# Two groups of the last batch taken out of its loop, epilogues moved between them, and the PSUM clear moved to ScalarE

**Profiler page.** How to read it: one execution, slowest core, us unless ns; L and a number is a source line. 1 busy time by engine, 2 the same in 40 slices (tenths; PEclk the granted TensorE clock), 3 DMA queues, 4 the chain that set the end, 5 groups by cost and what they waited for, 6 DMA issues and landing times.

```text
span 1215.5 us, 20227 instructions
## 1 busy us (share of the span) xinstructions
PE 1079.1 (89%) x5929; PEld 861.3 (71%) x5930; DVE 685.8 (56%) x1433; ACT 571.3 (47%) x915; POOL 111.9 (9%) x222
## 2 busy tenths in 40 slices
PE   6978898899857318999999999999999999999995
PEld 5755465565422117888889998889999999888894
DVE  6776164465272434557566445777445544576864
ACT  2227989878859413343342333444333233344541
POOL 0000001022041330001001000101000100010101
PEclk9999999999988659999999999999999999999998
DMA  9830000111022333325325222535222422253330
GB/s 304 301 135 1 0 35 1 70 70 70 0 88 86 131 123 124 102 71 186 103 69 184 69 69 69 199 111 173 83 87 69 164 69 69 77 192 133 130 122 23
DMA packets 79513, 126.51 MB, mean 104 GB/s; under 512 B 7766, under 2 KB 40662, under 8 KB 79474
## 3 DMA queue, kind: packets, MB, share of 16 engines
q1 hardware_dynamic: 68433, 99.92, 24.9%
q0 software_dynamic: 8336, 26.01, 5.8%
q10 hardware_dynamic: 2704, 0.10, 0.2%
HBM read 91.62 MB, written 37.90 MB: 107 GB/s over the span
## 4 chain that ended last, share of the span: by engine, by line
PE 57%; issue 3%; DVE 2%; DMA 1%; ACT 0%; POOL 0%; DVEq 0%; SPq 0%; ACTq 0%; POOLq 0%
PE PS L1325 29%; PE PS L1374 26%; PE PS L1313 1%; DMA xin<-dispatched 1%; DVE hh L1015 1%; DVE xl L1035 0%; ACT relu_out L625 0%; POOL out_dram L478 0%; DVE y_out L1058 0%; DVE y_out L1045 0%; DMA dispatched<-x_all,slot_idx 0%; DVE w2l L1006 0%; PE PS L1340 0%; POOL dispatched L467 0%; DVE hx L1029 0%
## 5 line engine op out<-in xcount | busy, mean ns | idle before, releaser
L625 ACT ACTIVATE relu_out<-PS,b1T 128x512 f32<-128x512 f32 (+1 forms) x256 | 137.4, 580 | 433.9 <-PE PS L1325 366.6
L561 ACT ACTIVATE h_ring<-featT,txtT 128x512 f32<-128x512 f32 x400 | 246.5, 708 | 37.4 <-PE PS L1251 26.3
L1325 PE MATMUL PS<-xh,w1h 128*128 (+2 forms) x704 | 234.9, 334 | 10.4 <-DVE xl L1035 5.2
L1325 PE MATMUL PS<-xh,w1l 128*128 (+2 forms) x704 | 234.1, 333 | 0.0
L1325 PE MATMUL PS<-xl,w1h 128*128 (+2 forms) x704 | 233.7, 332 | 0.0
L1015 DVE CAST hh<-relu_out 128x512 fp32r<-128x512 f32 x192 | 82.2, 428 | 252.2 <-ACT relu_out L625 252.2
L1374 PE MATMUL PS<-w2h,hh 128*128 128x512 f32 x506 | 203.1, 401 | 0.0
L1374 PE MATMUL PS<-w2l,hh 128*128 128x512 f32 x506 | 197.9, 391 | 0.0
L1374 PE MATMUL PS<-w2h,hl 128*128 128x512 f32 x506 | 197.6, 391 | 0.0
L1325 PEld LDWEIGHTS PS<-xh,w1h 128*128 128x128 f32 x704 | 133.5, 190 | 21.3 <-issue 14.0
L1325 PEld LDWEIGHTS PS<-xl,w1h 128*128 128x128 f32 x704 | 133.6, 190 | 6.7
(11 more groups left out here) (190 smaller groups left out, 1142.1 us busy)
## 6 DMA issues: line engine op xcount, KB each, us to landing
w1s<-in_L_ffn_w_dram SPq DMA_DIRECT2D x64, 512.0 KB, 4.4
w2s<-in_L_ffn_w_dram SPq DMA_DIRECT2D x64, 512.0 KB, 3.6
dispatched<-blank POOLq DMA_DIRECT2D x1, 10320.0 KB, 33.6
xin<-dispatched SPq DMA_DIRECT2D x7, 1290.0 KB, 7.8
x_all<-in_x_dram SPq DMA_DIRECT2D x8, 1024.0 KB, 15.9
out_dram<-x_all SPq DMA_DIRECT2D x8, 1024.0 KB, 4.8
b2wide<-in_L_ffn_b_dram SPq DMA_DIRECT2D x8, 256.0 KB, 8.2
xin<-dispatched SPq DMA_DIRECT2D x5, 258.0 KB, 5.0
```

The lines of the kernel that those rows point to most:

```text
L561: ins = act.activation(h_ring[:, t, c, :], featT[bb % 2][:, c, :], ACT.Tanh, bias=txtT[:, c, bb, ds(g * G + t, 1)])
L625: ins = act.activation(relu_out[:, f, cols], src, ACT.Relu, bias=b1T[:, ds(j * QF + f, 1)])
L1325: ins = pe.matmul(dst, wt[k][:, c, f * P:(f + 1) * P], xt[:, ds(e % 2, 1), c, a:z].rearrange("p k n -> p (k n)"), start=(c == 0 and m == 0 ...
```

**Timings so far.**

| what | us |
|---|---|
| median of 3 runs | 1220.44 (1220.01 to 1220.45) |
| profiled execution, its own time | 1217.24 |
| its span | 1215.5 |
| PE busy | 1079.1 (89%) |
| DVE busy | 685.8 (56%) |
| ACT busy | 571.3 (47%) |
| POOL busy | 111.9 (9%) |

**Computes.**

```python
# x: (8, 512, 512) fp32, ctx: (8, 77, 512), q_masks: (8, 77) with up to 20 keys at one
def xattn(features, textual_features, q_masks):      # features = layernorm(x)
    h = tanh((textual_features @ Ws)[:, None, :, :] + (features @ W)[:, :, None, :] + b)
    rho = einsum('bftd,d->bft', h, w[:, 0])
    rho = rho + (1.0 - q_masks)[:, None, :] * -1e30
    att = softmax(rho, axis=-1)
    txt_h = einsum('bft,btd->bfd', att, textual_features)
    w_s = tanh(txt_h @ Wcw.T + bcw)
    b_s = tanh(txt_h @ Wcb.T + bcb)
    return w_s * features + b_s

def experts(h):                                      # h = layernorm(x), 4096 tokens, E = 8
    probs = softmax(h @ gate_w.T + gate_b)
    idx, top_prob = argmax(probs), max(probs)
    pos = running count of tokens of this expert; keep = pos < 640
    buf[idx, pos] = h                                # rows gathered for each expert
    eout = relu(buf @ w1 + b1) @ w2 + b2             # 512 -> 2048 -> 512
    return eout[idx, pos] * top_prob * keep

x = x + xattn(layernorm(x), ctx, mask)
x = x + experts(layernorm(x))
```

**Change tried.** The first two groups of the last batch are written out ahead of its loop, which then starts at its third group; a count of at least three groups is enforced for that batch. ScalarE puts the gates' tanh and the scores' exponential of batches 5 and 6 between the halves of these groups, and their expert exponentials in front of the loop. VectorE and TensorE get matching orders. ScalarE clears PSUM by eight copies scaled by zero after the last counts are read; VectorE's memset is gone, and VectorE waits for the last dispatch before it splits the first expert's weights.

```diff
--- before.py
+++ after.py
@@ -36,6 +36,8 @@
     PAY = D + 4
     COL = 32
     RAW = 3
+    APART = 2
+    assert NG > APART
     assert DC * COL == P and G <= COL
     QF = 2
     NU = NF // QF
@@ -548,19 +550,27 @@
             act.wait_ge(s_lnx, B - 1)
 
             def key_groups(bb):
-                n = act.value_load(ctl[0:1, 0, bb:bb + 1], min_val=1, max_val=NG)
+                n = act.value_load(ctl[0:1, 0, bb:bb + 1], min_val=1, max_val=NG if bb < B - 1 else NG - APART)
                 k0 = act.value_load(ctl[0:1, 1, bb:bb + 1], min_val=0, max_val=B * NG)
                 return n, k0
+
+            def some_keys(bb, k0, g, which):
+                for t in which:
+                    wait_apart(act, s_hfree, (k0 + g) * G + t + 1)
+                    for c in range(DC):
+                        at = g * G + t
+                        col = slice(at, at + 1) if isinstance(at, int) else ds(at, 1)
+                        ins = act.activation(h_ring[:, t, c, :], featT[bb % 2][:, c, :], ACT.Tanh,
+                                             bias=txtT[:, c, bb, col])
+                    ins.then_inc(s_h, 1)
 
             def keys(bb, n, k0):
                 act.wait_ge(s_ffree, DC * (bb + 1))
                 with act.Fori(0, n) as g:
-                    for t in range(G):
-                        wait_apart(act, s_hfree, (k0 + g) * G + t + 1)
-                        for c in range(DC):
-                            ins = act.activation(h_ring[:, t, c, :], featT[bb % 2][:, c, :], ACT.Tanh,
-                                                 bias=txtT[:, c, bb, ds(g * G + t, 1)])
-                        ins.then_inc(s_h, 1)
+                    if bb == B - 1:
+                        some_keys(bb, k0, g + APART, range(G))
+                    else:
+                        some_keys(bb, k0, g, range(G))
 
             def score_exp(bb):
 
@@ -578,27 +588,41 @@
                 act.activation(lge[bb % 2][:, :, :], lgd[bb % 2][:, :, :], ACT.Exp).then_inc(s_lge, 1)
 
             n, k0 = key_groups(0)
-            for bb in range(B):
+            for bb in range(B - 2):
                 keys(bb, n, k0)
-                if bb + 1 < B:
-                    n, k0 = key_groups(bb + 1)
-                if 1 <= bb < B - 1:
+                n, k0 = key_groups(bb + 1)
+                if 1 <= bb:
                     score_exp(bb - 1)
                 if 2 <= bb:
                     gate_exp(bb - 2)
-                if bb == B - 1:
-                    gate_exp(B - 2)
                 if bb + 4 < B:
                     act.wait_ge(s_tfull, (bb + 3) * DC)
                     normalise(bb + 4)
-                if 1 <= bb < B - 1:
+                if 1 <= bb:
                     gate_tanh(bb - 1)
-                if bb >= B - 2:
-                    score_exp(bb)
-                    gate_tanh(bb)
+            keys(B - 2, n, k0)
+            n, k0 = key_groups(B - 1)
+            score_exp(B - 3)
+            gate_exp(B - 4)
+            act.wait_ge(s_ffree, DC * B)
+            some_keys(B - 1, k0, 0, range(G // 2))
+            gate_tanh(B - 3)
+            score_exp(B - 2)
+            some_keys(B - 1, k0, 0, range(G // 2, G))
+            gate_tanh(B - 2)
+            some_keys(B - 1, k0, 1, range(G))
+            gate_exp(B - 3)
+            gate_exp(B - 2)
+            keys(B - 1, n, k0)
+            score_exp(B - 1)
+            gate_tanh(B - 1)
             gate_exp(B - 1)
 
-
+            act.wait_ge(s_counts, B)
+            for q in range(PS.shape[1]):
+                ins = act.activation(PS[:, q, :].rearrange("p (a q) -> p a q", q=P),
+                                     ones[:, None, :].broadcast_to([P, 512 // P, P]), ACT.Copy, scale=0.0)
+            ins.then_inc(s_clear, 1)
             act.wait_ge(s_tiles, 1)
 
             def w1_high(j, k, n):
@@ -730,10 +754,12 @@
                                        group_edge[:, :, :], ALU.is_gt))
             pre.link(dve.tensor_reduce(counts[:, 1, :], past_edge[:, :, :], X, ALU.add))
             pre.link(dve.tensor_scalar(counts[:, 1, :], counts[:, 1, :], 1.0, None, ALU.max))
+            pre.link(dve.tensor_scalar(counts[:, 1, B - 1:B], counts[:, 1, B - 1:B], float(APART + 1), None, ALU.max))
             pre.link(dve.tensor_tensor_scan(counts[:, 2, :], ones[0:1, 0:B], counts[:, 1, :], 0.0,
                                             ALU.mult, ALU.add))
             pre.link(dve.tensor_tensor(counts[:, 3, :], counts[:, 2, :], counts[:, 1, :], ALU.subtract))
             pre.link(dve.tensor_copy(ctl[:, 0, :], counts[:, 1, :]))
+            pre.link(dve.tensor_scalar(ctl[:, 0, B - 1:B], counts[:, 1, B - 1:B], float(-APART), None, ALU.add))
             pre.link(dve.tensor_copy(ctl[:, 1, :], counts[:, 3, :]))
             dve.nop().then_inc(s_ctl, 1)
             pre.link(dve.tensor_tensor(bias_row[:, :, :], cnt_all[:, :, None].broadcast_to([P, B, T]),
@@ -852,13 +878,19 @@
             dve.wait_ge(s_preA, PRE_FILLS + late + 1)
             dve.tensor_copy(b1T[:, :], bankP[(late + 1) % 2][:, 0:E * NF]).then_inc(s_lateF, 1)
 
-            def score_rows(bb):
-                n = dve.value_load(ctl[0:1, 0, bb:bb + 1], min_val=1, max_val=NG)
+            def key_groups(bb):
+                n = dve.value_load(ctl[0:1, 0, bb:bb + 1], min_val=1, max_val=NG if bb < B - 1 else NG - APART)
                 k0 = dve.value_load(ctl[0:1, 1, bb:bb + 1], min_val=0, max_val=B * NG)
+                return n, k0
+
+            def rows_of_group(kk):
+                dve.wait_ge(s_hfree, kk * G + 2 * G)
+                dve.wait_ge(s_row, kk + 1)
+                dve.tensor_copy(rho_rows[:, :], bankR).then_inc(s_rfree, 1)
+
+            def score_rows(n, k0):
                 with dve.Fori(0, n) as g:
-                    dve.wait_ge(s_hfree, (k0 + g) * G + 2 * G)
-                    dve.wait_ge(s_row, k0 + g + 1)
-                    dve.tensor_copy(rho_rows[:, :], bankR).then_inc(s_rfree, 1)
+                    rows_of_group(k0 + g)
                 return k0 + n
 
             def key_row(r, bb):
@@ -947,37 +979,43 @@
             x_parts(2)
             dve.sem_inc(s_row, 1)
             ep = Chain(s_ep, 0)
-            for bb in range(B):
-                end = score_rows(bb)
-                if 1 <= bb < B - 1:
+            for bb in range(B - 2):
+                end = score_rows(*key_groups(bb))
+                if 1 <= bb:
                     attend(ep, bb - 1)
                 if 2 <= bb:
                     gates_of_experts(bb - 2)
-                if bb == B - 1:
-                    gates_of_experts(B - 2)
                 shift_scores(ep, bb, end)
-                if 2 <= bb < B - 1:
+                if 2 <= bb:
                     read_counts(bb - 2)
-                if bb == B - 1:
-                    read_counts(B - 2)
-                if 1 <= bb < B - 2:
+                if 1 <= bb:
                     second_rows(ep, bb - 1)
-                if bb + 2 < B:
-                    for c in range(DC):
-                        evac_f(bb + 2, c)
-                    logit_evac(bb + 2)
+                for c in range(DC):
+                    evac_f(bb + 2, c)
+                logit_evac(bb + 2)
                 if bb + 3 < B:
                     x_parts(bb + 3)
-                if bb >= B - 2:
-                    attend(ep, bb)
-                if bb == B - 2:
-                    second_rows(ep, bb - 1)
-                if bb + 2 < B:
-                    read_raw(bb + 2)
-                if bb == B - 2:
-                    read_counts(bb - 1)
-                if bb >= B - 2:
-                    second_rows(ep, bb)
+                read_raw(bb + 2)
+
+            end = score_rows(*key_groups(B - 2))
+            n, k0 = key_groups(B - 1)
+            attend(ep, B - 3)
+            gates_of_experts(B - 4)
+            shift_scores(ep, B - 2, end)
+            read_counts(B - 4)
+            attend(ep, B - 2)
+            second_rows(ep, B - 3)
+            rows_of_group(k0)
+            second_rows(ep, B - 2)
+            rows_of_group(k0 + 1)
+            read_counts(B - 3)
+            gates_of_experts(B - 3)
+            gates_of_experts(B - 2)
+            read_counts(B - 2)
+            end = score_rows(n, k0 + APART)
+            shift_scores(ep, B - 1, end)
+            attend(ep, B - 1)
+            second_rows(ep, B - 1)
             read_counts(B - 1)
             gates_of_experts(B - 1)
 
@@ -990,8 +1028,6 @@
                                        tile_edge[:, :, :], ALU.is_gt))
             fin.link(dve.tensor_reduce(load_n[:, 1, :], past_tile[:, :, :], X, ALU.add))
             dve.tensor_scalar(tiles_ctl[:, :], load_n[:, 1, :], 1.0, None, ALU.add).then_inc(s_tiles, 1)
-
-            dve.memset(PS[:, :, :], 0.0).then_inc(s_clear, 1)
 
             def rows_of(e):
                 return xin[:, ds(e % 2, 1), :, :].rearrange("p k s d -> p (k s) d")
@@ -1091,6 +1127,7 @@
                     first_turn(e + 1)
                 finish(e, last)
 
```

(66 more changed lines are left out.)

**After the run.** Faster: a run takes 1.2% less time than it did.

The changed kernel took 1204.61 us (median of 4 runs, 1204.09 to 1208.51) against 1220.22 us before in the same comparison (1217.01 to 1220.45). The ratio is 0.9879 with a 95% interval of 0.9852 to 0.9906: faster by about 1.2%, or 15.6 us between the medians. The two profiled executions, 1217.24 and 1204.33 us, are 12.9 us apart.

A forecast was written before the change was run, and what follows sets the result against it. Up to the first expert, a serial tail was taken to bound the kernel: ScalarE's tanh, then a chain through VectorE and GpSimd. Terms of 6.4 + 3.4 + 3.7 = 13.5 us gave 1207.0 us, range 1203.0 to 1212.0.

The forecast's parts named there:

- the sum of 13.5 us: Whole kernel: 6.4 us from tanh in ScalarE's waits, 3.4 us from GpSimd being idle, 3.7 us from the slow dispatch.
- Tanh moved into ScalarE's waits: ScalarE before the last batch's tanh: half a group fills each wait, 10.09 and 2.54 us; 7.4 us less idling, 6.4 net.
- About 1 us given back by the exponentials of the gates inside the tanh stream: ScalarE, last batch: the gates' exponentials now stand inside the stream and wait for their logits, costing about 1 us.
- GpSimd free when the last counts come: End of last batch: eight dispatches of batches 5 and 6 fall under the tanh, so GpSimd is idle at the counts; 3.4 us.
- The slow dispatch: Second of the last four dispatches: 4.68 us while VectorE clears PSUM and splits weights, others 0.98 us; moving both gains 3.7 us.
- Nothing behind the first row load changes: Behind the first row load: no change in time; two added small VectorE operations at the start are off the path.
- The strongest way to the other side: Last batch: VectorE holds the score bank through two epilogues, ScalarE stalls up to 16 us, about 1223 us; slower: chance 0.03.

**Why the prediction was right.**

The change was forecast faster by 13.4 us, at 1207.0 us; it took 1204.61 us, inside the range of 1203 to 1212. The profiled executions gained 12.9 us. The main cause is that the chain ahead of the expert stage became 11.6 us shorter, and three parts make up 11.2 of them: tanh in ScalarE's idle time (4.2 us), eight dispatches in GpSimd's idle time (3.3 us), and a dispatch that VectorE no longer holds up (3.7 us). Another 1.3 us, which was not forecast, came behind the first expert product; that the sum of 13.5 us lies so close to 12.9 is partly luck, as it makes up for some of what the first part fell short.

- **Tanh moved into ScalarE's waits: forecast 6.4 us, gained 4.2 us in the traces.** This is the term that was mis-sized. The step was that half a group of tanh fills 4.9 us of ScalarE's wait for the gates of batch 5 and the other half its 2.54 us wait for those of batch 6. The mechanism is right: with the first group's tanh put back behind the gates' tanh of batch 6, the kernel took 1210.77 us, 6.2 us more, and ScalarE waited 11.38 and 2.53 us again. Its last tanh then ended 66.4 us behind the exponential of batch 5's scores, 0.8 us later than before the change, so the new orders of VectorE and TensorE cost something by themselves. What was missed lies in the wait for the gates of batch 5, 10.09 us before: 4.9 us of tanh should have left 5.2 us of it, and 8.0 us were left (4.42 for a ring slot, 3.60 for the gates). TensorE needed 5.31 us for the last group of batch 6 instead of 3.62 us, because its granted clock was 0.50 from 346 to 348 where it had been 1.00 before; and VectorE stood still for 1.11 us ahead of that epilogue, where the two register loads of the last batch's counts now stand. TensorE's last group of batch 6 before and after, and VectorE's pause after:

```profile
344.33 3.62 PE L1251 MATMUL PS<-h_ring,wsel 128*4 128x512 f32 x32
```

```profile
344.27 5.31 PE L1286 MATMUL PS<-h_ring,wsel 128*4 128x512 f32 x32
...
351.55 0.47 DVE L911 TENSOR_REDUCE nd<-z 128x4 f32<-128x308 f32 x1 [1.11 <-issue]
```

  In both kernels TensorE had worked since 343.3 or 343.4 behind an idle stretch of 2.0 us. The windows of both kernels:

```profile
346.00:347.00 1.00, 1.00 (x16) 0.31 (x12) 0.00 (x0) 0.00 (x0) 0.00 (x0) 1.00 0.54 211
```

```profile
346.00:347.00 1.00, 1.00 (x8) 0.17 (x4) 0.00 (x0) 1.00 (x3) 0.00 (x0) 0.50 0.49 190
```

  The first fence is the kernel before, the second the changed one, both in TensorE's last group of batch 6; the granted clock is the third number from the right. Its fall isn't a fixed cost of the change: in the execution in which VectorE cleared PSUM and ScalarE didn't, with the split still waiting, the clock was 1.00 from 346 to 350, the wait for the gates was 1.90 us instead of 3.60, and the last tanh ended 59.7 us behind the exponential of batch 5's scores, against 61.4 us in the changed kernel and 65.6 us before. So the term is 4.2 or 5.9 us, by the clock. With the tanh put back, the clock was 1.00 there too, and against 59.7 us its 66.4 us are 6.7 us more, beside 6.9 us between the times of these two in the same comparison. The 1.11 us stands in every variant; that the register loads are its cause is read from the order of the program, and no run put them elsewhere.
- **About 1 us given back by the exponentials of the gates inside the tanh stream: less.** They open a gap of about 1 us (from 371.3 to 372.3), but the kernel before waited 0.36 us at the same place for a ring slot, and the changed one with the gates behind the loop 0.79 us. So the exponentials took back about 0.6 us against the kernel before.
- **GpSimd free when the last counts come: forecast 3.4 us, measured 3.3 us.** The lag from counts to GpSimd's first step fell from 3.37 us to 0.13 us. With the gates of batches 5 and 6 put back behind the loop alone, the lag was 3.4 us again and the kernel took 1206.68 us, 2.1 us more, a difference within the scatter. In its profiled execution the clock had not fallen and the last tanh came 1.9 us sooner, which hides part of the 3.3 us. Beside the kernel in which VectorE clears PSUM and the split waits, whose clock had not fallen either, it took 2.8 us more, and its last dispatch was issued 3.3 us later in the chain.
- **The slow dispatch: forecast 3.7 us, measured 3.7 us; the reason given was half right.** The prediction blamed VectorE's clear of PSUM and its split of the first weights together, and took both away. With the clear on VectorE again and the split waiting for the last dispatch, the dispatch stayed at 0.97 us and the kernel took 1203.86 us, so that the clear on its own costs nothing; with the split alone free the dispatch took 1.59 us. With both as before it took 4.68 us and the kernel 1207.36 us, 3.5 us more than with the clear alone. The same hold came with another VectorE operation of the split's size behind the clear (first dispatch 6.21 us, kernel 1211.05 us in one run), and not with an operation of four elements there (0.97 us). So a 128x1024 operation with two SBUF inputs holds GpSimd while it only stands in line behind the clear, and the dispatch ends 0.83 to 0.98 us behind it. Whether one SBUF input would do the same wasn't tried. The Trainium skill (SBUF — State Buffer, section Who interferes with whom) says that an operation with two SBUF inputs contends with a GpSimd instruction that reads SBUF. The dispatch reads `slot_idx` there, and the 1.59 us beside the running split, instead of 0.97, agree.
- **Nothing behind the first row load changes: nearly.** Another 1.3 us came up between the first expert product and the end. Of these 1.05 us are one gap of TensorE ahead of its third run of first-layer products, which the kernel before has and the changed one hasn't. The chain of the kernel before:

```profile
477.63 1.05 issue
478.68 5.73 PE PS L1325 x24
```

  The profile names no releaser for it, and no run was aimed at it. No profiled execution of the changed kernel or its variants has the gap, not even the one with clear and split as before. Its cause stays open.
- **The strongest way to the other side** was that VectorE, which holds the score bank through two epilogues, stalls ScalarE for up to 16 us. It didn't happen. Behind the first 16 tanh ScalarE's stream has gaps only of about 1 us around the exponentials, since TensorE catches up from the ring of four keys.

The forecast lies 2.4 us above the measured median. The profiled execution of before was itself 3 us under its median, and the 2.7 us by which the medians lie further apart than the two profiled executions are scatter that no trace explains; the interval of the ratio, times 1220.22 us, runs from 11.5 to 18.1 us.

**What to carry to other kernels.**

When an engine waits in its own program order for another engine's epilogue, look for work of the next stage whose inputs and buffers are already free: 16 tanh moved into two waits were worth 6 to 7 us here. Look also for small work that stands late in an engine's program though its inputs are ready early: eight dispatches held by two exponentials of 0.33 us together cost 3.3 us at the end of the chain. And before moving a long operation off an engine, find out which of two neighbours does the harm: here one wait did what the moved clear was thought to do.

**What the runs showed of the hardware.**

- A 128x1024 VectorE operation with two SBUF inputs held GpSimd's dispatch while it only stood behind a 3.47 us clear of PSUM: 4.68 us and, when it was ready from the start, 6.21 us instead of 0.97 to 1.10. Two operations of four elements at the same place, one gated and one not, held nothing (0.97 us). Where between four and 1024 elements the hold begins was not tried.
- TensorE's granted clock fell to 0.50 (1.2 GHz) during the last group of batch 6 in some executions and stayed at 1.00 (2.4 GHz) in others, with the same work and the same tanh beside it. The time from the exponential of batch 5's scores to the last tanh is therefore one of two: 61.4 us in the changed kernel, in the one with a short ungated operation behind VectorE's clear, and in the one with clear and split as before; 59.5 to 59.7 us in the other five whose tanh stood in the first wait. One fall cost 1.7 us. What decides between the two was not found.
- The exponential of batch 5's scores starts anywhere from 340.25 to 343.81 us in the profiled executions, ahead of all that differs between the kernels but two short operations. Single times can be compared to some 3 us only; points counted from there agree to tenths.
